# Causal units: the low part and the row normalisation moved from VectorE to GpSimd, and the sends of rows respaced

**Profile.** One profiled execution on the slowest core, in us unless ns is written; L12 is line 12 of the kernel. 1 busy time (PEld: TensorE's weight loads), 2 busy tenths in 40 slices (PEclk: granted clock), 3 DMA queues, 4 the chain that ended last, 5 costly groups with the idle time before them and its releaser, 6 DMA issues.

```text
span 808.5 us, 20449 instructions
## 1 busy us (share of the span) xinstructions
PE 639.6 (79%) x7679; PEld 385.6 (48%) x7679; DVE 571.9 (71%) x1304; ACT 462.8 (57%) x757; POOL 425.5 (53%) x643
## 2 busy tenths in 40 slices
PE   3456978889889688788888888888878999999900
PEld 1333434444345343343434343434433999999900
DVE  1545567766677688979897989898763788666536
ACT  1115656546567466566766676766766666555603
POOL 4006466565565444424463737465675756744545
PEclk8559899979899799999999999999987999999955
DMA  5637437446345262716261717261011223322174
GB/s 174 156 66 171 121 69 180 124 68 165 110 84 141 32 154 71 158 55 135 70 145 50 167 58 158 67 150 46 15 55 44 63 64 87 101 74 63 40 187 127
DMA packets 64717, 82.22 MB, mean 102 GB/s; under 512 B 7672, under 2 KB 56288, under 8 KB 61548
## 3 DMA queue, kind: packets, MB, share of 16 engines
q1 hardware_dynamic: 60300, 72.45, 37.6%
q0 software_dynamic: 4320, 8.47, 3.4%
HBM read 43.55 MB, written 37.17 MB: 100 GB/s over the span
## 4 chain that ended last, share of the span: by engine, by line
PE 38%; DMA 23%; DVE 16%; issue 7%; SPq 5%; ACT 5%; POOL 5%; ACTq 0%; POOLq 0%; DVEq 0%
DMA parts_dram<-parts 10%; DMA arena<-parts_dram 9%; PE pair_ps L1572 8%; PE pair_ps L1584 8%; PE side_ps L1423 7%; SPq L461 4%; PE pair_ps L1444 4%; PE pair_ps L1343 3%; DVE row_max L901 2%; POOL rows_dram L646 2%; DVE row_max L899 2%; DMA rows_dram<-rows,row_at 2%; ACT probs L728 2%; PE pair_ps L1403 2%; ACT parts L761 2%
## 5 line engine op out<-in xcount | busy, mean ns | idle before, releaser
L728 ACT ACTIVATE probs<-pair_ps 128x1024 f32<-128x1024 f32 x272 | 275.8, 1022 | 124.9 <-PE pair_ps L1343 123.1
L1423 PE MATMUL side_ps<-probs,v_aug 128*32 128x256 f32 (+3 forms) x2048 | 169.3, 428 | 6.4 <-ACT o_t L736 2.8
L621 POOL TENSOR_SCALAR_AFFINE_SELECT probs<-probs 128x512 f32<-128x512 f32 x96 | 61.5, 640 | 139.7 <-ACT probs L728 138.7
L1343 PE MATMUL pair_ps<-arena 50*128 50x256 bf16 (+3 forms) x1024 | 110.6, 294 | 23.2 <-DVE row_max L899 5.5
L890 DVE TENSOR_REDUCE row_max<-pair_ps 128x4 f32<-128x768 f32 x96 | 89.7, 953 | 47.2 <-PE pair_ps L1377 46.7
L854 ACT ACTIVATE arena<-pair_ps,arena 128x128 f32<-128x128 f32 x284 | 81.1, 369 | 55.5 <-PE pair_ps L1572 54.7
L687 POOL DMA_INDIRECT outputs_dram<-arena x71 | 70.4, 992 | 54.0 <-DVE arena L1245 42.3
L899 DVE TENSOR_REDUCE row_max<-pair_ps 128x2 f32<-128x1024 f32 x64 | 77.2, 1219 | 17.0 <-PE pair_ps L1403 16.7
L1343 PEld LDWEIGHTS pair_ps<-arena 50*128 50x128 bf16 x1024 | 33.2, 96 | 108.0 <-issue 46.3
L1423 PEld LDWEIGHTS side_ps<-probs,v_aug 128*32 128x32 f32 x2048 | 48.8, 112 | 64.2 <-issue 42.8
L1572 PE MATMUL pair_ps<-arena 128*128 128x128 f32 x568 | 75.9, 277 | 2.0 <-issue 1.6
(11 more groups left out here) (177 smaller groups left out, 1049.6 us busy)
## 6 DMA issues: line engine op xcount, KB each, us to landing
arena<-parts_dram SPq DMA_DIRECT2D x96, 192.0 KB
parts_dram<-parts SPq DMA_DIRECT2D x32, 384.0 KB, 3.1
parts_dram<-parts SPq DMA_DIRECT2D x32, 256.0 KB
pack<-in_pack SPq DMA_DIRECT2D x8, 578.0 KB, 7.8
arena<-rows_dram SPq DMA_DIRECT2D x71, 65.0 KB, 1.9
parts_dram<-parts SPq DMA_DIRECT2D x32, 128.0 KB
arena<-parts_dram SPq DMA_DIRECT2D x32, 128.0 KB
x_t<-in_x_t SPq DMA_DIRECT2D x8, 256.0 KB, 6.9
```

Of the source, the lines that this page charges most:

```text
L728: nc.scalar.activation(probs[:, n % PROBS, :], pair_ps[RING_AT["score", n][0]][:, :, :].rearrange("p b t -> p (b t)"), ACT.Exp, scale=SCAL ...
L1343: last = nc.tensor.matmul(pair[:, r, col:col + width], k_st[u % STACKS][own, gs, j * P:(j + 1) * P], q_st[u % STACKS][own, gs, q0:q0 + wid ...
L1423: last = nc.tensor.matmul(o_ps[c * VHEAD:(c + 1) * VHEAD, q0:q0 + width], v_aug[u % 2][:, j, first:first + VHEAD], probs[:, slot, r * T + ...
```

**Starting point.**

- median of 3 runs: 801.98 us (801.05 to 803.64)
- profiled execution: 810.24 us, span 808.5 us
- mean granted TensorE clock: 0.912
- TensorE busy: 639.6 us (79%)
- VectorE busy: 571.9 us (71%)
- ScalarE busy: 462.8 us (57%)
- GpSimd busy: 425.5 us (53%)
- 16 low parts on VectorE (L928): 19.6 us
- 32 row normalisations on VectorE (L998): 15.4 us busy

**Computes.**

```python
x = _layernorm(x + windowed_attention(x, w_qkv, w_out))          # 16 heads of 8, window of 128
x = _layernorm(x + block(x))

def block(x):                                                   # 16 heads of 8, causal
    h = _layer_norm(x, ln1_g, ln1_b)
    q, k, v = split(h @ w_qkv)
    o = softmax(where(causal, q k^T * hd ** -0.5, min)) v
    x_resid = x + o @ w_o
    xf = _layer_norm(x_resid, ln2_g, ln2_b)                     # 4096 rows of 128
    probs = softmax(xf @ w_gate); top_w, top_i = top_k(probs, 2) # 8 experts
    out = sum over e of gate_e * (gelu(xf @ w1[e] + b1[e]) @ w2[e] + b2[e])
    return out + x_resid
```

**Patch.** The low part of the projections of units 10 to 15 (made in the causal iterations 8 to 13) and the normalisation of the routed rows of all eight causal units are issued on GpSimd. The low part comes after the mask of step 3, and the rows after the mask of step 11, one step before where they stood on VectorE. The eight sends, one each at steps 0 to 7 before, stand at steps 0, 1, 2, 5, 6, 7, 8 and 9. In the windowed iterations the low part stays on VectorE. The waits of the moved operations go with them.

```diff
--- before.py
+++ after.py
@@ -181,6 +181,8 @@
 }
 JOB_UNIT = {"xt": 2, "v": 1, "shift": 1, "on": -1, "out": -1, "xf": -1, "logits": -1, "rank": -1}
 TURN_STEP = 3
+SEND_STEPS = (0, 1, 2, 5, 6, 7, 8, 9)
+LOW_STEP, APPLY_STEP = 3, 11
 
 
 def project_at(it, k):
@@ -655,6 +657,24 @@
                 else:
                     nc.gpsimd.tensor_tensor(rstd[:, 0, :], var_eps[:, 0, :], neg_half[:, 0, :], ALU.pow).then_inc(rstd_done, 1)
 
+            def apply_rows(w):
+
+                b = w - B
+                pool.wait_ge(rstd_done, w + 1)
+                if b:
+                    pool.wait_ge(misc_filled, JOB["xf", w - 1])
+                    pool.wait_ge(rows_out, b * (CHOICES * 16))
+                    pool.wait_ge(rows_copied, b)
+                for t in range(NT):
+                    last = nc.gpsimd.tensor_scalar(rows[:, 0, t, 0:C], y[:, t, :], mean_var[:, t, 0:1], rstd[:, 0, t:t + 1],
+                                                   ALU.subtract, ALU.mult)
+                last.then_inc(applied, 1)
+
+            def low_part(u):
+
+                pool.wait_ge(middle_ready, u + 1)
+                nc.gpsimd.tensor_tensor(parts[:, 2, :, :], rest[:, :, :], parts[:, 1, :, :], ALU.subtract).then_inc(low_ready, 1)
+
             def add_residual(w):
 
                 b = w - B
@@ -668,10 +688,14 @@
                         mask(it, k)
                     if real(w) and k == 10:
                         root(w)
+                    if real(w) and layer(w) == CAUSAL and k == APPLY_STEP:
+                        apply_rows(w)
                     if real(w) and layer(w) == CAUSAL and k == 12:
                         add_residual(w)
-                    if real(it - 2) and layer(it - 2) == CAUSAL and k < CHOICES:
-                        send(it - 2 - B, k)
+                    if real(it + 2) and layer(it) == CAUSAL and k == LOW_STEP:
+                        low_part(it + 2)
+                    if real(it - 2) and layer(it - 2) == CAUSAL and k in SEND_STEPS:
+                        send(it - 2 - B, SEND_STEPS.index(k))
                     if it == UNITS - 2 and k == 13:
                         plan_constants()
                 if it == -1:
@@ -692,6 +716,7 @@
                 if n + Y_LAG + 1 == CHAIN["root"]:
                     root(LAST)
                 if n + Y_LAG + 1 == CHAIN["apply"]:
+                    apply_rows(LAST)
                     add_residual(LAST)
                 send_block(n)
                 if 0 <= n + Y_LAG + 1 - CHAIN["send"] < CHOICES:
@@ -981,23 +1006,12 @@
             def apply(w):
 
                 dve.wait_ge(rstd_done, w + 1)
-                if layer(w) == LOCAL:
-                    nc.vector.tensor_tensor(h_part[:, :], var_eps[:, 0, :], rstd[:, 0, :], ALU.mult).then_inc(h_part_done, 1)
-                    for t in range(NT):
-                        nc.vector.tensor_scalar(resid[:, w, t, :], y[:, t, :], mean_var[:, t, 0:1], rstd[:, 0, t:t + 1],
-                                                ALU.subtract, ALU.mult)
-                    dve.wait_ge(h_part_done, w + 1)
-                    nc.vector.tensor_tensor(h_scale[:, w, :], h_part[:, :], rstd[:, 1, :], ALU.mult).then_inc(x1_ready, 1)
-                else:
-                    b = w - B
-                    if b:
-                        dve.wait_ge(misc_filled, JOB["xf", w - 1])
-                        dve.wait_ge(rows_out, b * (CHOICES * 16))
-                        dve.wait_ge(rows_copied, b)
-                    for t in range(NT):
-                        last = nc.vector.tensor_scalar(rows[:, 0, t, 0:C], y[:, t, :], mean_var[:, t, 0:1], rstd[:, 0, t:t + 1],
-                                                       ALU.subtract, ALU.mult)
-                    last.then_inc(applied, 1)
+                nc.vector.tensor_tensor(h_part[:, :], var_eps[:, 0, :], rstd[:, 0, :], ALU.mult).then_inc(h_part_done, 1)
+                for t in range(NT):
+                    nc.vector.tensor_scalar(resid[:, w, t, :], y[:, t, :], mean_var[:, t, 0:1], rstd[:, 0, t:t + 1],
+                                            ALU.subtract, ALU.mult)
+                dve.wait_ge(h_part_done, w + 1)
+                nc.vector.tensor_tensor(h_scale[:, w, :], h_part[:, :], rstd[:, 1, :], ALU.mult).then_inc(x1_ready, 1)
 
             def top_two(w):
 
@@ -1202,14 +1216,14 @@
                         add_input(before["out"])
                     for u, m in MAXIMA.get((it, k), ()):
                         maximum(u, m)
-                    if project_at(it, k - 1) is not None:
+                    if project_at(it, k - 1) is not None and layer(it) == LOCAL:
                         low_part(project_at(it, k - 1))
                     if real(w):
                         if k == 9:
                             moments(w)
                         if k == 10:
                             variances(w)
-                        if k == 12:
+                        if k == 12 and layer(w) == LOCAL:
                             apply(w)
                     if "logits" in before:
                         top_two(before["logits"])
@@ -1256,8 +1270,6 @@
                     moments(LAST)
                 if m == CHAIN["variances"]:
                     variances(LAST)
-                if m == CHAIN["apply"]:
-                    apply(LAST)
                 if m == CHAIN["logits"]:
                     top_two(LAST)
                 if m == CHAIN["choose"]:
```

**After the run.** Run time went up by 3.9%.

The kernel after takes 834.51 us (median of 10 runs, 828.53 to 837.47) against 803.52 us (median of 10) for the kernel before in the same comparison: the ratio is 1.0394, with a 95% interval of 1.0359 to 1.0430. The prediction was 795 us. One of the ten executions of the kernel before took 1155.56 us: the median keeps it, while the ratio leaves it out and is one of means.

What follows compares the result with a forecast made beforehand. In the causal stage no engine had much room, and VectorE's own length was taken as mostly on the path. 10 us gained less 3 us of waiting gave about 7 us less: 795 us, 8 times in 10 between 785 and 806.

Steps and rivals of the forecast that it cites:

- VectorE gives back 21 us, half of it gained, 10 us: Causal stage: six low parts (7.4 us) and seven normalisations (13.5 us) leave VectorE; TensorE is as full, so half counts.
- GpSimd's part fits in its 24 free us of 50: Causal stage: GpSimd, busy 26.00 of 50 us, has room for the moved work, though its masks come later around steps 4 and 12.
- The durations: Moved work on GpSimd in the causal stage: a low part of about 2.3 us, and four short operations of 2 us together.
- The four short operations: The row normalisation's operations moved to GpSimd in the causal iterations, estimated at 2 us together.
- GpSimd waits 2 to 4 us for the sends: At the normalisation in most iterations: last send two steps later, normalisation one step earlier, so GpSimd waits for the landing.
- Masks are two steps ahead, so most of the wait is absorbed, 0.5 us an iteration: Six iterations with sends: masks lead the products that read them, so the landing wait costs only 3 us in all.
- The way to a slower kernel: Sends land behind stack loads, GpSimd stands 5 us or more at step 11, TensorE stalls 3 us an iteration: 808 us; slower 0.20.

**Why the prediction was wrong.**

The forecast was 795 us, and 785 to 806 as its range; measured were 834.51 us. The kernel became 3.9% slower (834.51 against 803.52 us, ratio 1.0394) because work was put into GpSimd's queue, and in that queue stand the masks of every step and, behind them, the rows that TensorE transposes at step 14. Two costs of about the same size make it up:

- **The wait for the landing, 14 to 16 us.** The normalisation may not overwrite `rows` before the eight sends of the unit before have landed. GpSimd stood there 3.3 to 5.6 us in each of the four iterations that have both sends and stack loads, 18.5 us in all, and TensorE stood 4.5 to 6.7 us ahead of the transposition. With a second buffer of `rows` and nothing else changed the time fell from 834.51 to 818.15 us.
- **The normalisation itself on GpSimd, 15 us.** With two buffers the kernel took 818.15 us with the normalisation on GpSimd and 803.53 us with it on VectorE. On GpSimd it takes 3.15 us against 1.8 to 2.4, with the residual (1.25 us) right behind it, and the masks come late: TensorE's weight loads waited 16.4 us for the second mask of steps such as 12 and 13, against 4.9 us with the normalisation on VectorE. Alone, with the sends and the low part as in the kernel before and two buffers, it cost 11 to 12 us (811.72 against 799.72, ratio 1.0141). That it costs is shown by taking it away; that it costs through the late masks is read from these waits, and no run kept it on GpSimd and gave the masks more lead.

With both removed (two buffers, and the normalisation on VectorE), the low part on GpSimd and the spread sends were left, 803.53 us against 799.72, at a ratio of 1.0031 (0.9991 to 1.0072): no difference that can be told.

Point by point:

- **"VectorE gives back 21 us, half of it gained, 10 us": wrong.** This step failed first. VectorE's busy time fell by 15.0 us, and no run came out faster for it. That VectorE was busy 42 us in 50 showed that it had work, not that the path was waiting for that work. In the kernel with two buffers and only the low part and the spread sends moved, so with no wait for a landing, the causal iterations behind the first took 39.3 to 39.5 us against 39.9, and one 40.8 against 41.7: 0.4 to 0.9 us each for 1.23 us taken off, and nothing that can be told in the time. The first changed iteration of the kernel after, with neither sends nor a moved normalisation, took 38.6 us against 40.4, but with two buffers and the same work there it took 39.8. The next one had both moved operations and still no sends, and took 40.0 us against 39.9.
- **"GpSimd's part fits in its 24 free us of 50": right as a sum, wrong as an argument.** Its free time is not where the work was put. Around step 11, in an iteration with eight sends, it was busy 13.3 of 14 us in the kernel with two buffers, and 8.8 to 9.6 of 14 in the kernel before.
- **The durations:** the low part was forecast at 2.3 us and took 2.13. The four short operations were put at 2 us together and took 3.15. And the sum has no term for what they do to the masks behind them: it says that the masks come later and charges nothing for it, where the runs show 15 us.
- **"GpSimd waits 2 to 4 us for the sends": the mechanism was right and the size too small.** It waited 3.3 to 5.6 us in four of the six iterations with sends, and not at all in the two without stack loads. Before, in two of the four iterations VectorE already waited 0.3 to 0.4 us for the landing, so those had no slack: the spread sends alone, with VectorE normalising, gave 13.5 us of waiting and 820.59 us, and the low part alone, with which the last send went out 1.1 us later and took up to 8.5 us to land, gave 7.4 us of waiting and 808.50 us.
- **"Masks are two steps ahead, so most of the wait is absorbed, 0.5 us an iteration": wrong, and this is the largest miss: 3 us in the sum, and 14 to 16 us by the run with two buffers.** The rows go to the transposition at step 14, which has no such lead; TensorE stood 0.9 us ahead of it even in the kernel before. A wait of 4.42 us plus the 3.15 us of work left TensorE idle for 5.57 us. And with no landing to wait for, TensorE still waited for the masks behind the normalisation and the residual.
- **The way to a slower kernel** was named, at 808 us: GpSimd stands still at step 11, masks and the transposition stall TensorE. That is what happened, though with 4 to 8 us in each of the four iterations in place of 3, and 834.51 us in place of 808. Its chance of 0.20 was far too low for a row that showed a landing 0.2 us ahead of its reader and a change that moved the two toward each other by three steps.

The Trainium skill, page "GPSIMD Engine Reference", section "Engine selection", holds that an elementwise operation with two inputs is about twice as slow on GpSimd, and one with one input roughly at line rate. The low part has two inputs and took 1.73 times as long (2126 against 1226 ns), near to it. The normalisation has one tensor input, and took 1.45 times as long by the means (798 against 551 ns), and 1.8 times by the medians (787 against 436 ns, as VectorE's own went from 334 to 1366 ns); here the measurement decides.

Undoing the spread sends alone took the time from 834.51 to 831.00 us, which the noise does not tell from no gain (the intervals of the ratios overlap): the wait fell from 18.5 to 13.9 us, and TensorE's weight loads waited 22.4 us for the masks in place of 14.5. What stays open is why the last send takes 6.0 to 8.3 us to land while the stack loads run. In the iteration that has sends and no stack loads, it had landed at most 3.0 us after it went out (596.09 us; the normalisation began at 599.06 without a wait). That points at the loads, but the iteration differs in other things too, and no run took the loads away from the others.

**What to carry to other kernels.**

An engine with half of its time free can still be the wrong place: ask what stands behind the new work in its queue, how many steps ahead of its reader that is, and whether the free time lies there. Where a write-after-read wait ends within a fraction of a microsecond of its reader, as the landing of the sends did, count on paying for every move of either side, or give the buffer a second copy before moving anything. And take the gain of a relieved engine from what waited for it, not from its busy share.

**What the runs showed of the hardware that was not expected.**

A short VectorE operation with both ends in SBUF was held, in most cases until GpSimd's run of back-to-back instructions ended and not for one of them. The high part of the negated maxima took 194 ns in the median and 197 at most with the low part alone on GpSimd, and 3.17 us where the normalisation was there too: it started at 417.67 us and ended at 420.84, and GpSimd, which worked without a gap from 414.03, ended its run at 420.79. The timeline of GpSimd in that run (two buffers, the normalisation alone moved):

```profile
417.87 1.26 POOL L682 TENSOR_TENSOR resid<-y,resid 128x512 f32<-128x512 f32 x1
419.09 0.40 POOL L634 TENSOR_SCALAR_AFFINE_SELECT probs<-probs 128x256 f32<-128x256 f32 x1
419.45 0.40 POOL L636 TENSOR_SCALAR_AFFINE_SELECT probs<-probs 128x256 f32<-128x256 f32 x1
419.81 0.62 POOL L639 TENSOR_SCALAR_AFFINE_SELECT probs<-probs 128x512 f32<-128x512 f32 x1
420.39 0.40 POOL L631 TENSOR_SCALAR_AFFINE_SELECT probs<-probs 128x256 f32<-128x256 f32 x1
...
423.23 0.41 POOL L631 TENSOR_SCALAR_AFFINE_SELECT probs<-probs 128x256 f32<-128x256 f32 x1 [2.44 <-ACT probs L751]
```

Moved to ScalarE, that operation took 0.26 us, and the next one on VectorE (two SBUF inputs) was held in its stead, for 2.9 to 3.1 us, while maxima read from PSUM ran on at 1.23 us beside the normalisation on GpSimd. The Trainium skill, page "SBUF — State Buffer", section "SBUF: two separate sides", tells of a port pair that VectorE and GpSimd share as an exclusive lock, held "for the whole instruction". The trace agrees that a VectorE operation from SBUF to SBUF can be shut out while GpSimd works, but here the block spanned at least five GpSimd instructions, the longest of 1.26 us. It is no fixed rule: in the last iteration with this work the hold ended 1.7 us ahead of the end of GpSimd's run, among instructions that only write constants, and with two buffers and everything moved the operation with two SBUF inputs was once let go after 1.23 us, at the end of the residual (at 375.83 us), with 1.6 us of masks still to come back to back. It looked like 15 to 17 us of lost time, summed over the run, and giving it back gained nothing: with both VectorE operations gone the kernel took 818.90 us against 818.15; TensorE was waiting for the masks in the same stretch.
